# The first message phase of a four-layer graph network: contexts as six passes of high and low parts

## Chip, cores, metric

One core of one Trainium2 chip. The metric is the device time of one execution in microseconds, median of the runs.

## What is computed

64 graphs of 128 nodes with 384 features pass four pre-normalised residual layers. The change lies in the second (`_L1_gnn_ref`), which runs two stages (index j = 0, 1; called A and B, or `first` and `second`) per graph:

```python
u = jnp.einsum('bid,bjd->bij', h, h) / temper
a = jax.nn.softmax(u, axis=-1)
delta = a * adjacency_matrix
attn = delta / (jnp.sum(delta, axis=-1, keepdims=True) + 1e-10)
hl = h @ wl.T + b_l
hs = h @ ws.T + b_s
hr = h @ wr.T + b_r
diag_a = jnp.diagonal(attn, axis1=1, axis2=2)
ctx = einsum('bij,bjd->bid', attn * upper, hl) + diag_a[..., None] * hs + einsum('bij,bjd->bid', attn * lower, hr)
o = (ctx - mean) / jnp.sqrt(var + LN_EPS) * g + beta
return jax.nn.relu(o)
```

Then x = x + result. All inputs are float32.

## The kernel before

Graphs go in pairs (G = 2, 32 pairs); a pair's 256 nodes are T. The layer is one loop over k: `cycle_1` treats stage B of pair k and stage A of pair k+1 together. Each engine has its own list of calls in program order (the functions `cycle_1` in the blocks of TensorE, ScalarE, VectorE and GpSimd, L2090 to L2500); semaphores join them, and an engine that waits holds all that is queued behind on it.

For one stage and pair: TensorE transposes h (L1599) and builds the Gram matrix (`pe_gram`, L1634). ScalarE copies h from PSUM and makes its high part (`act_h`, L1716 to L1723), VectorE the low part (`dve_low_h`, L1777). The three projections (left, right, self) of each graph are `pe_linears`: products of high and low parts, nine passes each (`product`, L111 to L113), through two PSUM banks (`ring`) in turn. VectorE adds the bias to the left and right one on the way to SBUF (`dve_side`, L1832), ScalarE scales the self one (`act_self`, L1741), GpSimd adds its bias (`pool_self_bias` L1941, `pool_add_self` L1949). Softmax: `dve_row_max` L1788, `dve_negate` L1794, `act_exps` L1730, `dve_edges` L1807 (times the adjacency), `dve_diagonal` L1814 to L1825. TensorE transposes delta (`pe_transpose_delta`, L1651) and VectorE writes it with two triangle masks as deltaT (`dve_triangles`, L1841). The context of each graph is two float32 products in one PSUM bank, which the trace shows as two instructions each:

```python
nc.tensor.matmul(self.ctx[:, 0:D], self.ET[:, g, 0, :], self.left[:, g, :], start=True, stop=False)
nc.tensor.matmul(self.ctx[:, 0:D], self.ET[:, g, 1, :], self.right[:, g, :], start=False, stop=True)
```

`dve_scale_context` (L1879) reads it and frees the bank; stats and aggregate follow (L1893, L1899), ScalarE's `act_rstd` (L1762), `dve_normalise` (L1915 for A, L1919 and L1924 for B), and for B `final_relu` and `final_add` on GpSimd (L1974, L1979). The next pair's input norm (L379, L390, L422) is in VectorE's list too. `steps` gives 31 cycles; pair 0 of A runs ahead of them and pair 31 of B behind, among the next phase's first work. `splits1.pool_low` is GpSimd's part in preparing weights (L200).

Of the kernel before, what the change touches and what calls it, by code (L numbers as in the profile page):

```python
# [25 lines left out]
P = 128  # L26
D = 384
# [1389 lines left out]
class StagePlaces:  # L1417
# [15 lines left out]
    def finish(self, core, ctx):  # L1433
# [13 lines left out]
        self.q = sb("q", [P, G])  # L1447


class SidePlaces:  # L1450


    def __init__(self, core, ctx, tag):
        def sb(name, shape):
            return ctx.enter_context(core.nc.sbuf_tensor(f"{tag}_{name}", shape, F32))

        self.left = sb("hl", [P, G, D])
        self.right = sb("hr", [P, G, D])
        self.self_ = sb("hs", [P, G, D])
        self.self_bias = sb("hs_bias", [P, G, D])  # L1460
        self.ET = sb("deltaT", [P, G, 2, P])
# [25 lines left out]
class Stage:  # L1487
# [3 lines left out]
    def __init__(self, core, places, own, kind, weights, biases):  # L1491
# [9 lines left out]
        if kind == 1:  # L1501
            self.left, self.right, self.self_, self.self_bias = own.left, own.right, own.self_, own.self_bias
            self.ET, self.junk, self.sum_e, self.sum_d = own.ET, own.junk, own.sum_e, own.sum_d
            self.diag, self.diag_r, self.row_max, self.shift = own.diag, own.diag_r, own.row_max, own.shift
# [13 lines left out]
        if kind == 1:  # L1518
            self.ET_full = sig("deltaT_full", 1)
            self.ET_ready = sig("deltaT_ready", 1)  # L1520
            self.diag_ready = sig("diag_ready", 1)
# [212 lines left out]
    def act_self(self, act, k, g):  # L1734
# [3 lines left out]
        if g == 0:  # L1738
# [3 lines left out]
                             scale=self.diag_r[:, g:g + 1]).then_inc(self.free[n % 2].sem, 1)  # L1742

# [84 lines left out]
    def dve_side(self, dve, k, g, i):  # L1828
# [3 lines left out]
        self.nc.vector.tensor_tensor((self.left, self.right)[i][:, g, :], self.ring[n % 2][:, 0:D],  # L1832
                                     self.biases[i], ALU.add).then_inc(self.free[n % 2].sem, 1)

    def dve_triangles(self, dve, k):
# [5 lines left out]
        nc.vector.tensor_tensor(self.ET[:, :, :, :], src, mask, ALU.mult).then_inc(self.ET_ready.sem, 1)  # L1841

# [87 lines left out]
    def pool_self(self, pool, k):  # L1930
        self.pool_self_bias(pool, k)
        for g in range(G):
            self.pool_add_self(pool, k, g)

# [679 lines left out]
```

## Time and profile before

| | us |
|---|---|
| median of 3 runs | 3075.21 (3074.77 to 3075.25) |
| profiled execution | 3073.14 |
| its span on the core | 3071.3 |
| granted TensorE clock, mean | 0.994 |

The phase of the change takes about 660 to 1640 us of the span. The views of the trace are read as follows. The busy shares say which engine could bound the time; the table by stretch says the same of one phase. In the lists of instructions in order of time, the first number is the start in us, the second the duration; "x2" means that two instructions that follow each other are merged, and the duration is that of both. The bracket at the end is the engine's idle time ahead of it and what ended it.

### The profile page before, as it was taken

What the parts mean: (1) busy time and instruction counts of PE and PEld (TensorE: products, weight loads), DVE (VectorE), ACT (ScalarE), POOL (GpSimd) and SP (SyncE); (2) the same over time, 40 slices, a digit from 0 to 9 for tenths busy, and PEclk for the clock granted to TensorE, in tenths of its full rate; (3) what the DMA queues carried; (4) which work ended last, traced back from release to release, by engine and by line L of the source; (5) the groups of instructions that cost most, each with busy time, mean ns of one, the idle gap of its engine ahead of it and who ended that gap; (6) DMA issues with size and microseconds to landing.
All of it is one profiled execution on the core that took longest, in us unless ns stands there. A gap on an engine that the chain in (4) does not pass through costs nothing.

```text
span 3071.3 us, 80909 instructions
## 1 busy us (share of the span) xinstructions
PE 3009.5 (98%) x27200; PEld 2775.6 (90%) x27200; DVE 2404.2 (78%) x5044; ACT 1651.2 (54%) x5686; POOL 1072.5 (35%) x1099
## 2 busy tenths in 40 slices
PE   8999999989999999999999999999999989999998
PEld 7999999978999999999988999999999989999997
DVE  7888888876878878877877777777777777777776
ACT  6888888873333333333333333333333348888887
POOL 3333333323434334344443222122222234444443
PEclk9999999999999999999999999999999999999999
DMA  4111111112110111111012111111111111111110
GB/s 150 47 48 43 41 47 46 39 39 80 39 41 29 41 39 36 34 39 40 30 42 70 46 51 51 51 51 48 41 48 51 48 49 53 51 55 53 48 55 33
DMA packets 145230, 149.21 MB, mean 49 GB/s; under 512 B 9744, under 2 KB 142736, under 8 KB 145168
## 3 DMA queue, kind: packets, MB, share of 16 engines
q1 hardware_dynamic: 145168, 148.42, 15.4%
q8 instruction: 35, 0.57, 0.1%
q14 instruction: 27, 0.22, 0.0%
HBM read 98.05 MB, written 50.33 MB: 48 GB/s over the span
## 4 chain that ended last, share of the span: by engine, by line
PE 74%; DVE 1%; ACT 1%; issue 0%; POOL 0%; POOLq 0%; DVEq 0%; ACTq 0%
PE second_ring L111 7%; PE first_ring L111 7%; PE first_ring L112 6%; PE first_ring L113 6%; PE second_ring L113 6%; PE second_ring L112 6%; PE l_front L111 4%; PE l_front L113 3%; PE l_front L112 3%; PE l_back L726 3%; PE first_U L1690 2%; PE second_U L1690 2%; PE l_SO L717 2%; PE l_back L750 2%; PE first_ctx L1703 1%; PE second_U L1634 1%
## 5 line engine op out<-in xcount | busy, mean ns | idle before, releaser
L916 ACT ACTIVATE l_probs<-l_s,l_s_shift 128x128 f32<-128x128 f32 x1536 | 594.7, 396 | 21.6 <-DVE l_s_shift L1092 21.6
L916 ACT ACTIVATION_READ_ACCUMULATOR l_probs<-l_s,l_s_shift 128x1 f32 x1536 | 298.8, 195 | 0.0
L111 PE MATMUL second_ring<-graph_weight_hi,second_hT_hi 128*128 128x384 f32 x768 | 281.8, 367 | 0.3 <-DVE second_hT_lo L1777 0.3
L923 ACT ACTIVATE l_probsT<-l_back 128x512 f32<-128x512 f32 x384 | 217.0, 598 | 105.8 <-PE l_back L726 102.8
L111 PE MATMUL first_ring<-graph_weight_hi,first_hT_hi 128*128 128x384 f32 x768 | 267.2, 348 | 0.7 <-DVE first_hr L1832 0.7
L113 PE MATMUL first_ring<-graph_weight_hi,first_hT_lo 128*128 128x384 f32 x768 | 258.8, 337 | 0.0
L112 PE MATMUL first_ring<-graph_weight_lo,first_hT_hi 128*128 128x384 f32 x768 | 258.7, 337 | 0.0
L113 PE MATMUL second_ring<-graph_weight_hi,second_hT_lo 128*128 128x384 f32 x768 | 257.9, 336 | 0.0
L112 PE MATMUL second_ring<-graph_weight_lo,second_hT_hi 128*128 128x384 f32 x768 | 257.7, 336 | 0.0
L1974 POOL TENSOR_SCALAR second_t<-second_t 128x768 f32<-128x768 f32 x64 | 177.6, 2775 | 221.2 <-DVE second_t L1924 221.2
L1083 DVE TENSOR_TENSOR l_s<-l_SO,l_bias 128x1536 f32<-128x1536 f32 x128 | 224.1, 1751 | 30.1 <-PE l_SO L717 27.1
L726 PE MATMUL l_back<-ident,l_probs 128*128 128x128 f32 x1536 | 214.3, 276 | 12.8 <-DVE l_oT L1143 4.7
L1088 DVE TENSOR_REDUCE l_s_max<-l_s 128x12 f32<-128x1536 f32 x128 | 223.1, 1743 | 2.2
L726 PEld LDWEIGHTS l_back<-ident,l_probs 128*128 128x128 f32 x1536 | 181.2, 142 | 21.7 <-ACT l_probs L916 8.8
L1336 POOL TENSOR_TENSOR l_oT_lo<-l_oT,l_oT_hi 128x384 fp32r<-128x384 f32 x64 | 64.2, 1003 | 344.3 <-ACT l_oT_hi L934 344.3
L111 PE MATMUL first_ring<-first_hT_hi,graph_weight_hi 128*128 128x256 f32 x576 | 178.7, 310 | 3.9 <-DVE first_hT_lo L1777 2.1
L111 PE MATMUL l_front<-l_hT_hi,l_wq_hi 128*128 128x256 f32 x576 | 170.6, 296 | 2.1 <-DVE l_hT_lo L1062 2.1
L111 PE MATMUL l_front<-l_hT_hi,l_wk_hi 128*128 128x256 f32 x576 | 165.4, 287 | 0.2 <-DVE l_wk_lo L192 0.2
L111 PE MATMUL second_ring<-second_hT_hi,graph_weight_hi 128*128 128x256 f32 x576 | 164.2, 285 | 0.0
L113 PE MATMUL l_front<-l_hT_hi,l_wq_lo 128*128 128x256 f32 x576 | 163.4, 284 | 0.0
L112 PE MATMUL l_front<-l_hT_lo,l_wq_hi 128*128 128x256 f32 x576 | 163.3, 284 | 0.0
L112 PE MATMUL l_front<-l_hT_lo,l_wk_hi 128*128 128x256 f32 x576 | 162.8, 283 | 0.0
(220 smaller groups left out, 9548.2 us busy)
## 6 DMA issues: line engine op xcount, KB each, us to landing
x_mid<-x SPq DMA_DIRECT2D x96, 384.0 KB, 2.5
x<-x_mid SPq DMA_DIRECT2D x96, 384.0 KB, 3.2
x<-in_x SPq DMA_DIRECT2D x32, 384.0 KB, 3.2
out<-x SPq DMA_DIRECT2D x32, 384.0 KB, 2.5
l_adj<-in_adj SPq DMA_DIRECT2D x64, 128.0 KB, 2.9
first_adj<-in_adj SPq DMA_DIRECT2D x64, 128.0 KB, 2.5
second_adj<-in_adj SPq DMA_DIRECT2D x64, 128.0 KB, 2.2
first_adjT<-in_adjT SPq DMA_DIRECT2D x32, 128.0 KB, 2.6
```

The source lines that it names most:

```text
L111: nc.tensor.matmul(out, lh, rh, start=c == 0, stop=False)
L112: nc.tensor.matmul(out, lh, rl, start=False, stop=False)
L113: ins = nc.tensor.matmul(out, ll, rh, start=False, stop=c == n - 1)
L717: ins = nc.tensor.matmul(S[:, r, c, :], qT[rows, parity, c, t], kT[rows, parity, c, t], start=True, stop=True)
L726: ins = nc.tensor.transpose(slot[:, r * P:(r + 1) * P], probs[:, g, r, c, :], core.ident[:, :])
L916: ins = nc.scalar.activation(probs[:, g, r, c, :], s[:, g, r, c, :], ACT.Exp, bias=s_shift[:, g, r, c:c + 1], accum_out=s_sum[:, g, c, r:r ...
L923: nc.scalar.activation(probsT[:, g, c].rearrange("p r k -> p (r k)"), back[slot][:, :], ACT.Copy).then_inc(back_free[slot].sem, 1)
L1083: nc.vector.tensor_tensor(s[:, g], S, b[:, None, None, :].to_broadcast([P, R, C, P]), ALU.add).then_inc(s_taken.sem, 1)
L1088: nc.vector.tensor_reduce(s_max[:, g], s[:, g], AX.X, ALU.max).then_inc(max_ready.sem, 1)
L1336: nc.gpsimd.tensor_tensor(oT.lo[:, g], oT_f[:, g], oT.hi[:, g].bitcast(F32), ALU.subtract).then_inc(oT_lo_ready.sem, 1)
L1690: ins = nc.tensor.matmul(self.U[rows, 2 * g * P:2 * (g + 1) * P][:, needed], self.hT_f[:, c, t][:, rows], sides[:, needed], start=c == 0, ...
L1974: ops.tensor_scalar(self.t[:, :, :], self.t[:, :, :], 0.0, 0.0, ALU.max, ALU.add).then_inc(self.relu_done.sem, 1)
```

## The change

In the first message phase alone:

- A context becomes six passes: deltaT (called ET) and the two sides hl and hr are each split into a high part and a low part, and `product` adds high x high, high x low and low x high for both sides.
- ScalarE makes the high parts: `act_side_high`, four a stage and pair (128x384), and `act_delta_t_high`, one (128x512).
- GpSimd makes the sides' low parts: `pool_side_low`, four a stage and pair (128x384). VectorE makes deltaT's low part: `dve_delta_t_low` (128x512).
- TensorE waits for the low parts ahead of a context, and A's two contexts move behind one more block of B's projections each.
- On VectorE, `dve_triangles` of A moves ahead of `dve_negate` and `dve_low_h` of B, `dve_negate` ahead of `dve_low_h`, B's first side right behind its edges, and B's triangles ahead of A's aggregates.
- On ScalarE and GpSimd the new calls stand between the old ones; GpSimd's `final_relu` of pair k-1 now stands between two low parts.

```diff
@@ pe_side_contexts
         if g == 0:
-            pe.wait_ge(self.ET_ready.sem, at(self.ET_ready, k, 1))
-        for n in (2 + 3 * g, 3 + 3 * g):
-            pe.wait_ge(self.free[n % 2].sem, at(self.free[n % 2], k, n // 2 + 1))
+            pe.wait_ge(self.ET_lo_ready.sem, at(self.ET_lo_ready, k, 1))
+        pe.wait_ge(self.side_lo_ready.sem, at(self.side_lo_ready, k, 2 * g + 2))
         pe.wait_ge(self.ctx_free.sem, at(self.ctx_free, k, g))
-        nc.tensor.matmul(self.ctx[:, 0:D], self.ET[:, g, 0, :], self.left[:, g, :], start=True, stop=False)
-        nc.tensor.matmul(self.ctx[:, 0:D], self.ET[:, g, 1, :], self.right[:, g, :], start=False, stop=True
-                         ).then_inc(self.ctx_full.sem, 1)
+        product(nc, self.ctx[:, 0:D], [(self.ET_hi[:, g, i, :], self.ET_lo[:, g, i, :]) for i in range(2)],
+                [(self.side_hi[i][:, g, :], self.side_lo[i][:, g, :]) for i in range(2)]).then_inc(self.ctx_full.sem, 1)
@@ new functions
+    def act_side_high(self, act, k, g, i):
+        n = 2 + 3 * g + i
+        act.wait_ge(self.free[n % 2].sem, at(self.free[n % 2], k, n // 2 + 1))
+        self.nc.scalar.activation(self.side_hi[i][:, g, :], self.sides[i][:, g, :], ACT.Copy
+                                  ).then_inc(self.side_hi_ready.sem, 1)
+    def act_delta_t_high(self, act, k):
+        act.wait_ge(self.ET_ready.sem, at(self.ET_ready, k, 1))
+        self.nc.scalar.activation(self.ET_hi[:, :, :, :], self.ET[:, :, :, :], ACT.Copy
+                                  ).then_inc(self.ET_hi_ready.sem, 1)
+    def dve_delta_t_low(self, dve, k):
+        dve.wait_ge(self.ET_hi_ready.sem, at(self.ET_hi_ready, k, 1))
+        self.nc.vector.tensor_tensor(self.ET_lo[:, :, :, :], self.ET[:, :, :, :],
+                                     self.ET_hi[:, :, :, :].bitcast(F32), ALU.subtract
+                                     ).then_inc(self.ET_lo_ready.sem, 1)
+    def pool_side_low(self, pool, k, g, i):
+        pool.wait_ge(self.side_hi_ready.sem, at(self.side_hi_ready, k, 2 * g + i + 1))
+        self.nc.gpsimd.tensor_tensor(self.side_lo[i][:, g, :], self.sides[i][:, g, :],
+                                     self.side_hi[i][:, g, :].bitcast(F32), ALU.subtract
+                                     ).then_inc(self.side_lo_ready.sem, 1)
@@ TensorE, cycle_1
-                B1.pe_linears(pe, k, 0, (0,))
+                B1.pe_linears(pe, k, 0, (0, 1))
                 A1.pe_context(pe, k + 1, 0)
-                B1.pe_linears(pe, k, 0, (1,))
+                B1.pe_linears(pe, k, 0, (2,))
                 A1.pe_context(pe, k + 1, 1)
-                B1.pe_linears(pe, k, 0, (2,))
@@ ScalarE, cycle_1
                 A1.act_self(act, k + 1, 0)
+                A1.act_side_high(act, k + 1, 0, 0)
+                A1.act_side_high(act, k + 1, 0, 1)
+                A1.act_side_high(act, k + 1, 1, 0)
                 B1.act_exps(act, k)
+                A1.act_delta_t_high(act, k + 1)
+                A1.act_side_high(act, k + 1, 1, 1)
+                A1.act_self(act, k + 1, 1)
                 if more:
                     norm1.act_rstd(act, k + 2)
...
-                A1.act_self(act, k + 1, 1)
...
+                B1.act_side_high(act, k, 0, 0)
+                B1.act_side_high(act, k, 0, 1)
                 B1.act_self(act, k, 0)
-                A1.act_rstd(act, k + 1)
...
+                B1.act_side_high(act, k, 1, 0)
+                B1.act_delta_t_high(act, k)
+                B1.act_side_high(act, k, 1, 1)
+                A1.act_rstd(act, k + 1)
                 B1.act_self(act, k, 1)
@@ VectorE, cycle_1
                 B1.dve_row_max(dve, k)
+                A1.dve_triangles(dve, k + 1)
+                B1.dve_negate(dve, k)
                 B1.dve_low_h(dve, k)
-                B1.dve_negate(dve, k)
-                A1.dve_triangles(dve, k + 1)
                 A1.dve_side(dve, k + 1, 1, 1)
                 B1.dve_edges(dve, k, parity)
+                B1.dve_side(dve, k, 0, 0)
+                A1.dve_delta_t_low(dve, k + 1)
                 B1.dve_diagonal(dve, k)
...
                 A1.dve_scale_context(dve, k + 1, 0)
-                B1.dve_side(dve, k, 0, 0)
...
                 A1.dve_stats(dve, k + 1, 1)
+                B1.dve_triangles(dve, k)
                 A1.dve_aggregate(dve, k + 1, 0)
                 B1.dve_side(dve, k, 1, 1)
                 A1.dve_aggregate(dve, k + 1, 1)
-                B1.dve_triangles(dve, k)
+                B1.dve_delta_t_low(dve, k)
                 A1.dve_normalise(dve, k + 1)
@@ GpSimd, cycle_1
                 A1.pool_self_bias(pool, k + 1)
+                A1.pool_side_low(pool, k + 1, 0, 0)
+                A1.pool_side_low(pool, k + 1, 0, 1)
                 A1.pool_add_self(pool, k + 1, 0)
+                A1.pool_side_low(pool, k + 1, 1, 0)
                 if late:
                     B1.final_relu(pool, nc.gpsimd, k - 1)
+                A1.pool_side_low(pool, k + 1, 1, 1)
                 A1.pool_add_self(pool, k + 1, 1)
                 B1.pool_self_bias(pool, k)
+                B1.pool_side_low(pool, k, 0, 0)
+                B1.pool_side_low(pool, k, 0, 1)
                 B1.pool_add_self(pool, k, 0)
                 if late:
                     B1.final_add(pool, nc.gpsimd, k - 1)
+                B1.pool_side_low(pool, k, 1, 0)
+                B1.pool_side_low(pool, k, 1, 1)
                 B1.pool_add_self(pool, k, 1)
```

The lists for pair 0 of A and pair 31 of B get the same calls.

## Rows read from the trace of the kernel before

**Rows 1.** The page, busy us of each engine.
```profile
PE 3009.5 (98%) x27200; PEld 2775.6 (90%) x27200; DVE 2404.2 (78%) x5044; ACT 1651.2 (54%) x5686; POOL 1072.5 (35%) x1099
```
**Rows 2.** Table by stretch: start:end, length, busy us per engine, clock, DMA.
```profile
680.00:700.00 20.00, 14.86 (x86) 13.62 (x86) 11.53 (x27) 9.86 (x20) 1.95 (x2) 0.74 0.16 48
...
745.00:1600.00 855.00, 854.20 (x4923) 783.09 (x4922) 683.16 (x1864) 278.34 (x784) 358.22 (x300) 1.00 0.12 36
...
1600.00:1620.00 20.00, 18.35 (x134) 17.23 (x136) 14.11 (x37) 6.30 (x17) 6.74 (x8) 1.00 0.14 42
```
**Rows 3.** Two lines' instructions, 745 to 1600 us: ns min/median/max, first and last start.
```profile
L1841 DVE TENSOR_TENSOR first_deltaT<-first_U,triangles x30: 674/677/682, 758.5 to 1583.3; 128x512 f32<-128x512 f32 x30
...
L1777 DVE TENSOR_TENSOR first_hT_lo<-first_hT,first_hT_hi x30: 945/948/950, 745.7 to 1570.6; 128x768 fp32r<-128x768 f32 x30
```
**Rows 4.** TensorE in order of time around one context of A.
```profile
1015.23 0.34 PE L111 MATMUL second_ring<-graph_weight_hi,second_hT_hi 128*128 128x384 f32 x1
...
1016.81 0.81 PE L1666 MATMUL first_ctx<-first_hl,first_deltaT 128*128 128x384 f32 x2
...
1017.81 0.63 PE L111 MATMUL second_ring<-graph_weight_hi,second_hT_hi 128*128 128x384 f32 x1
1018.28 0.34 PE L112 MATMUL second_ring<-graph_weight_lo,second_hT_hi 128*128 128x384 f32 x1
```
**Rows 5.** VectorE in order of time, first half of the same cycle.
```profile
1010.33 2.23 DVE L1924 SCALAR_TENSOR_TENSOR second_t<-second_t,second_rstd,constants 128x384 f32<-128x384 f32 x2
1012.48 0.54 DVE L1832 TENSOR_TENSOR first_hl<-first_ring,constants 128x384 f32<-128x384 f32 x1
...
1013.28 1.11 DVE L1777 TENSOR_TENSOR second_hT_lo<-second_hT,second_hT_hi 128x768 fp32r<-128x768 f32 x1
1014.32 0.15 DVE L1794 TENSOR_SCALAR second_shift<-second_row_max 128x2 f32<-128x2 f32 x1
```
**Rows 6.** GpSimd in order of time in the same cycle.
```profile
1010.83 1.31 POOL L1949 TENSOR_TENSOR first_hs<-first_hs,first_hs_bias 128x384 f32<-128x384 f32 x1
1012.76 2.78 POOL L1974 TENSOR_SCALAR second_t<-second_t 128x768 f32<-128x768 f32 x1 [0.62 <-DVE second_t L1924]
...
1024.44 1.85 POOL L1979 TENSOR_TENSOR x<-x,second_t 128x768 f32 x1
```
**Rows 7.** VectorE in order of time, a window with one instruction of L1924.
```profile
1011.19 1.37 DVE L1924 SCALAR_TENSOR_TENSOR second_t<-second_t,second_rstd,constants 128x384 f32<-128x384 f32 x1
```
**Rows 8.** VectorE and GpSimd in order of time, prologue of the phase.
```profile
710.19 1.43 DVE L1777 TENSOR_TENSOR first_hT_lo<-first_hT,first_hT_hi 128x768 fp32r<-128x768 f32 x1 [0.86 <-ACT first_hT_hi L1723]
...
711.99 2.12 DVE L1794 TENSOR_SCALAR first_shift<-first_row_max 128x2 f32<-128x2 f32 x1
...
710.76 3.33 POOL L200 TENSOR_TENSOR graph_weight_lo<-weight_raw,graph_weight_hi 128x1152 fp32r<-128x1152 f32 x1
```
**Rows 9.** Groups by line: count, busy us, mean ns of one, idle before.
```profile
L1336 POOL TENSOR_TENSOR l_oT_lo<-l_oT,l_oT_hi 128x384 fp32r<-128x384 f32 x64 | 64.2, 1003 | 344.3 <-ACT l_oT_hi L934 344.3
...
L934 ACT ACTIVATE l_oT_hi<-l_oT 128x384 fp32r<-128x384 f32 x64 | 33.7, 526 | 1.5 <-DVE l_oT L1143 1.5
```
**Rows 10.** VectorE in order of time, second half of the same cycle.
```profile
1015.98 0.16 DVE L1814 SCALAR_TENSOR_TENSOR second_q<-second_sum_e,second_sum_d 128x2 f32<-128x2 f32 x1
...
1017.09 1.02 DVE L379 BATCH_NORM_STATS2 in_stats<-x 128x6 f32 x2 [0.18 <-issue]
1018.30 0.62 DVE L1879 SCALAR_TENSOR_TENSOR x<-first_ctx,first_r,first_hs 128x384 f32<-128x384 f32 x1 [0.19 <-PE first_ctx L1667]
...
1024.30 0.56 DVE L1832 TENSOR_TENSOR second_hl<-second_ring,constants 128x384 f32<-128x384 f32 x1 [1.75 <-PE second_ring L113]
...
1027.33 0.87 DVE L1915 TENSOR_SCALAR first_t<-x,first_moments,first_rstd 128x384 f32<-128x384 f32 x2
```
**Rows 11.** ScalarE and TensorE in order of time at the end of the cycle.
```profile
1028.12 0.93 ACT L1716 ACTIVATE first_hT<-first_ring 128x256 f32<-128x256 f32 x3
...
1029.39 1.50 PE L1634 MATMUL first_U<-first_hT 128*128 128x128 f32 x12
```

More of the change, by code:

```diff
@@ L1447, in finish, with sb @@
         self.q = sb("q", [P, G])
+        self.side_hi = [sb(f"{n}_hi", [P, G, D], F32R) for n in ("hl", "hr")]
 class SidePlaces:
     def __init__(self, core, ctx, tag):
[L1454 to L1458, printed above, removed]
+        def sb(name, shape, dt=F32):
+            return ctx.enter_context(core.nc.sbuf_tensor(f"{tag}_{name}", shape, dt))
+        with ExitStack() as inner:
+            whole = lambda name, shape: inner.enter_context(core.nc.sbuf_tensor(f"{tag}_{name}", shape, F32))
+            self.side, self.ET = [whole("hl", [P, G, D]), whole("hr", [P, G, D])], whole("deltaT", [P, G, 2, P])
+        self.side_lo = [sb("hl_lo", [P, G, D], F32R), sb("hr_lo", [P, G, D], F32R)]
+        self.ET_lo = sb("deltaT_lo", [P, G, 2, P], F32R)
         self.self_ = sb("hs", [P, G, D])
         self.self_bias = sb("hs_bias", [P, G, D])
-        self.ET = sb("deltaT", [P, G, 2, P])
+        self.ET_hi = sb("deltaT_hi", [P, G, 2, P], F32R)
         self.junk = sb("junk", [P, G, P])
@@ L1501, in __init__ @@
         if kind == 1:
-            self.left, self.right, self.self_, self.self_bias = own.left, own.right, own.self_, own.self_bias
+            self.self_, self.self_bias = own.self_, own.self_bias
             self.ET, self.junk, self.sum_e, self.sum_d = own.ET, own.junk, own.sum_e, own.sum_d
+            self.sides, self.side_hi, self.side_lo = own.side, places.side_hi, own.side_lo
+            self.ET_hi, self.ET_lo = own.ET_hi, own.ET_lo
             self.diag, self.diag_r, self.row_max, self.shift = own.diag, own.diag_r, own.row_max, own.shift
@@ L1831, in dve_side @@
         dve.wait_ge(self.full[n % 2].sem, at(self.full[n % 2], k, n // 2 + 1))
-        self.nc.vector.tensor_tensor((self.left, self.right)[i][:, g, :], self.ring[n % 2][:, 0:D],
+        self.nc.vector.tensor_tensor(self.sides[i][:, g, :], self.ring[n % 2][:, 0:D],
                                      self.biases[i], ALU.add).then_inc(self.free[n % 2].sem, 1)
@@ L2273, in _ @@
             A1.act_self(act, 0, 0)
+            A1.act_side_high(act, 0, 0, 0)
+            A1.act_side_high(act, 0, 0, 1)
+            A1.act_side_high(act, 0, 1, 0)
+            A1.act_delta_t_high(act, 0)
+            A1.act_side_high(act, 0, 1, 1)
             A1.act_self(act, 0, 1)
@@ L2422, in _ @@
             A1.dve_side(dve, 0, 1, 1)
+            A1.dve_delta_t_low(dve, 0)
             A1.dve_context(dve, 0, 0)
@@ L2453, in _ @@
             B1.dve_side(dve, NP - 1, 1, 1)
+            B1.dve_delta_t_low(dve, NP - 1)
             A2.dve_delta_t(dve, 0, 0)
@@ L2505, in _ @@
             constants1.wait(pool)
-            A1.pool_self(pool, 0)
+            A1.pool_side_low(pool, 0, 0, 0)
+            A1.pool_self_bias(pool, 0)
+            A1.pool_side_low(pool, 0, 0, 1)
+            A1.pool_add_self(pool, 0, 0)
+            A1.pool_side_low(pool, 0, 1, 0)
+            A1.pool_side_low(pool, 0, 1, 1)
+            A1.pool_add_self(pool, 0, 1)
             splits1.pool_low(pool)
```

20 lines of the change are left out of this document (15 added, 5 removed).

## The prediction

> **What bounds the kernel now.** I read the engines' busy shares first [rows 1]: TensorE is busy for 3009.5 of 3071.3 us, VectorE 78%, ScalarE 54%, GpSimd 35%. Then the table by stretch [rows 2], because the change lies in one phase only: from 745 to 1600 us, the steady part of the first message phase, TensorE is busy 854.2 of 855 us at a granted clock of 1.00 (the 2.4 GHz level). Nothing but its own instruction stream sets the time there, so a microsecond taken from that stream counts in full, as long as no wait comes in its place. VectorE is busy 683.2 us and GpSimd 358.2 us of the 855. The period of one step over k follows from the first and last of 30 equal instructions [rows 3]: (1583.3 - 758.5) / 29 = 28.44 us. Per step TensorE then has 28.4 us of work, VectorE 22.7, GpSimd 11.9, ScalarE 9.3.
>
> **What it removes from TensorE.** A context starts at 1016.81; the second projection pass behind it starts at 1018.28 [rows 4]. Nine projection passes from 1015.23 to 1016.81 give 0.1756 us a pass. The old context with its change of number kind thus costs 1.47 - 0.176 = 1.29 us, and six passes of the projections' form (128x128 held, 384 columns streamed) cost 6 x 0.1756 = 1.05 us. That is 0.24 us a context. There are four contexts a step; the B contexts stand between float32 transposes and Gram products, where the change of kind is now paid at both ends, so I take 0.95 us a step rather than 0.97. Over 31 steps this is 29 us, if TensorE never waits.
>
> **What it adds elsewhere.** Per step: ScalarE gets eight copies of 128x384 at 0.53 us [rows 9] and two of 128x512, 0.65 us by size (an estimate from that row), 5.5 us in sum, on an engine that idles two thirds of the time. VectorE gets two subtractions of 128x512, each two thirds of the 0.95 us that a 768-wide one takes alone [rows 3], about 0.6 us. GpSimd gets eight subtractions of 128x384 at 1.00 us [rows 9], 8.0 us: it goes from 11.9 to about 20 of 28 us. No engine is full by this count. No DMA is added or moved.
>
> **What the count leaves out: VectorE and GpSimd exclude each other.** The row to look at is a single VectorE instruction [rows 7]: with two operands in SBUF and 384 columns, it takes 1.37 us where it and its twin take 2.23 us together [rows 5], and its end, 1012.56, is 0.42 us behind the end of GpSimd's addition (1010.83 + 1.31 = 1012.14) [rows 6]. It waited for GpSimd and then ran. The prologue shows the same and its reverse [rows 8]: VectorE's low part (710.19, 1.43 us) ends late behind one GpSimd product of weights, the next GpSimd one is stretched to 3.33 us, and the two-element scaling L1794 takes 2.12 us, until that one ends at 714.09; in the cycle it takes 0.15 us [rows 5]. Reads of PSUM are not held up (L1832 stays at 0.54 us), and GpSimd's max/add pass L1974 holds nobody up for its 2.78 us [rows 6]: L1794 beside it still takes 0.15 us.
> The Trainium skill (SBUF — State Buffer, Who interferes with whom) states this as a rule: a VectorE instruction with two SBUF inputs, or in a two-port mode, and a GpSimd one that reads SBUF exclude each other for a whole instruction, and the later one blocks. The trace agrees for the tensor-tensor work and not for L1974. By that rule this change costs time, without it the engine totals would let it gain.
> So each VectorE instruction with two SBUF operands that meets a stream of GpSimd products waits up to one of them, 0.93 us net of its start, and in such a stream the engines take turns: the four products of L1919 and L1924 alternate with GpSimd's three [rows 5 to 7].
>
> **The step walked through**, in the clock of the cycle shown; the first half up to 1012.48 stays as it is, since GpSimd's third product there is merely a side's low part in place of the addition.
> (a) *Low part of B's h.* After the side at 1012.48, row maximum ends 1013.28 [rows 5], the triangles, moved ahead, take 0.60 net of their start [rows 3], and negate (L1794) is issued at 1013.88. GpSimd runs low part A(0,1) from 1012.5 and the addition to 1014.38. Negate waits 0.5 us. Behind it low part A(1,0), ready since 1013.5, runs to 1015.35; dve_low_h comes after that and takes 1.04 [rows 5]: it ends at 1016.4. TensorE wants it at 1015.23 [rows 4]: a wait of 1.25 us. If VectorE gets the lock twice running, it ends at 1015.5: 0.3 us. I take 0.8, the middle, as no row shows so short an instruction ahead of a waiting pair. Queued behind TensorE's wait is all of B's projection work.
> (b) *A's first context.* B's first projection block now starts near 1016.5. VectorE takes B's first side at 1018.36, issues the low part of deltaT at 1018.83; GpSimd's max/add pass has ended near 1018.15, so low part A(1,1) holds it to 1019.1. It ends 1019.7, wanted at 1019.65: 0.15 us with the signal, for which the old trace's gaps between engines are 0.1 to 0.2 us.
> (c) *A's second context.* It needs the result bank, which dve_scale_context frees. Ahead of that on VectorE stand B's diagonal (1015.98 to 1017.09 in the old cycle), stats (1.02) and the scaling (0.62) [rows 10]. The diagonal waits for GpSimd's addition to 1020.65, then 0.93 + 0.95 + 0.6 gives 1023.1; TensorE wants it at 1022.5: 0.7 us. Without the GpSimd block it would be hidden with 0.2 to spare.
> (d) *B's first context.* side_high of B stands on ScalarE behind norm1.act_rstd, so GpSimd starts B's low parts only near 1024.3 and is then busy without a gap: two low parts, addition, the 1.85 us residual sum [rows 6], two low parts, addition. VectorE reaches the low part of B's deltaT 3.0 us behind its third side from 1024.30 to 1027.33 [rows 10], that is 1026.1 + 3.0; the residual sum holds it until 1029.6, it ends 1030.15, wanted at 1029.8: 0.5 us.
> (e) *B's second context.* dve_normalise, 0.87 us for two [rows 10], alternates with the two low parts (2 x 0.93), so the bank is freed at 1033.45 instead of before 1032.65 when the Gram products end: 0.95 us. The second low part itself ends only at 1032.5.
> The sum of the waits is 0.8 + 0.15 + 0.7 + 0.5 + 0.95 = 3.1 us a step; less 0.95, it is +2.15. Ends: with (a) at 1.25, +2.6; no lock effect, -0.8. **31 steps: +67 us.** The prologue and the hand-over to the next phase add some 2 us: GpSimd's three weight products [rows 8] start behind four more low parts, and their cost is bounded by 4 x 1.0 us above and by nothing below, as TensorE has other waits there. From the profiled execution's own 3073.1 us this gives 3142; the runs' median lies 2.1 us above it, so **3144 us**.
>
> **Rivals.**
> 1. *The waits are covered, the gain comes through* (faster). If GpSimd's products fall beside VectorE's PSUM reads, low_h ends about 1015.0 against 1015.23, the deltaT low part 0.1 ahead of need, and only the Gram wait is left: ScalarE's act_h ended 1029.05 for 1029.39 [rows 11], the context that covers it is 0.24 us shorter, and a copy and act_rstd now stand right before it: 0.15 to 0.5 us. Net -0.45 to -0.8 a step: 3051 to 3063, middle **3057**. For it: GpSimd is idle in 8 of 28 us even then. Against it: the order fixes where its stream lies.
> 2. *Only some of the waits bind.* The five stand one behind another on VectorE, and a wait of TensorE gives VectorE time back before the next. With two or three of them, 1.0 to 2.3 us against 0.95, middle 1.6: 3073 + 31 x 0.65 + 4 = **3097** (3079 to 3119).
> 3. *The passes aren't cheaper.* Six weight loads instead of four could cost more; at 0.215 us a pass the gain is nil. The projection rows with the same shapes speak against it [rows 4]. With rival 1's cover: 3075.
> 4. *The clock.* Between 680 and 700 us TensorE was busy 14.9 of 20 us and the granted clock was 0.74 [rows 2]; between 1600 and 1620, 18.4 of 20 at 1.00. The walk leaves it busy for 27.5 of 30.6 us, near the latter, so I leave the clock full; a mean of 0.95 would add 1.4 us a step, 45 us.
> 5. *Slower, decided at one point:* (a) alone at full price, 1.25 against 0.95, already ends above before: 3073 + 31 x 0.3 = 3082, plus the start. It decides as soon as low_h ends 0.95 us behind 1015.23, with nothing else late.
>
> **Numbers.** Forecast case (most waits bind, 3119 to 3158 by its ends, and 0.6 us a step more for one further GpSimd product, 3178) 0.50; rivals 2 and 5, 0.21; covered, 3057, 0.18; passes dearer or gain and waits even, 0.08; clock, above 3178, 0.03. Range 3060 to 3178: it takes in the milder half of rival 1 and leaves out some 0.15. Faster by over 0.2% (6 us) 0.19, within 0.2% 0.08, slower 0.73; 0.2% is about what a measurement of this kernel can tell from no change.
>
> **What would show it.** The period of L1841's instructions (28.44 before): 30.6 by the forecast, 27.8 by rival 1. TensorE's idle time ahead of its first B projection with releaser second_hT_lo, and ahead of both second contexts with releaser dve_scale_context. L1794, low_h and dve_normalise stretched to 0.6, 1.9 and 1.3 us. The six passes at 0.176 us. The granted clock at 1.00 after 745 us. I am wrong if GpSimd's products take turns otherwise than in [rows 5, 6], or if VectorE reaches the contexts' banks earlier than my walk has it.

## The result, and the profile after

| | before | changed |
|---|---|---|
| median, 5 runs each | 3074.8 us | 3089.9 us |
| ratio | 1 | 1.0053, 95% interval 1.0042 to 1.0064 |
| span of the profiled execution | 3071.3 us | 3089.0 us |
| one step of the loop, steady | 28.44 us | 28.67 us |

The change makes the kernel slower by 15 us; 3144 was forecast, with 3060 to 3178 as its range. The direction was forecast, the size was 70 us against 15. First the page after, engines and clock; the first line answers to [rows 1]:

```profile
PE 3014.9 (98%) x27456; PEld 2816.6 (91%) x27456; DVE 2537.7 (82%) x5108; ACT 1790.4 (58%) x6006; POOL 1375.1 (45%) x1355
```

The table by stretch after, columns as in [rows 2] (the last three numbers are clock, DMA share and GB/s):

```profile
745.00:1615.00 870.00, 857.06 (x5182) 819.66 (x5181) 812.42 (x1928) 411.30 (x1091) 645.63 (x543) 1.00 0.12 36
...
1610.00:1620.00 10.00, 7.11 (x37) 6.67 (x38) 7.02 (x11) 2.71 (x7) 2.56 (x5) 0.66 0.32 92
```

In the first stretch VectorE is busy 93% of the time (80% before) and GpSimd 74% (42% before). TensorE still looks full, and its work did become less; the two can only both hold if it waits in places too short to stand out. The second line is from the end of the phase: there TensorE idles and the granted clock is 0.66. The same instructions as in [rows 3] give the step, (1590.8 - 759.5) / 29 = 28.67 us. The triangles have another place in VectorE's list than before, so the parts of the span are dated by B's Gram product, whose neighbours on TensorE are the same in both kernels, and by an instruction of the next phase:

```profile
L1862 DVE TENSOR_TENSOR first_deltaT<-first_U,triangles x30: 672/675/677, 759.5 to 1590.8; 128x512 f32<-128x512 f32 x30
...
755.04 1.50 PE L1645 MATMUL second_U<-second_hT 128*128 128x128 f32 x12
...
1586.43 1.50 PE L1645 MATMUL second_U<-second_hT 128*128 128x128 f32 x12
...
L1876 DVE TENSOR_TENSOR second_uw<-second_U,second_w x32: 691/692/693, 1671.4 to 2506.9; 128x512 f32<-128x512 f32 x32
```

The same in the kernel before:

```profile
752.93 1.50 PE L1634 MATMUL second_U<-second_hT 128*128 128x128 f32 x12
...
1577.88 1.50 PE L1634 MATMUL second_U<-second_hT 128*128 128x128 f32 x12
...
L1848 DVE TENSOR_TENSOR second_uw<-second_U,second_w x32: 691/692/692, 1655.9 to 2489.6; 128x512 f32<-128x512 f32 x32
```

Laid against each other, the 17.7 us between the two profiled spans divide so:

| from ... to | before | changed | difference |
|---|---|---|---|
| start to B's first steady Gram product | 752.9 | 755.0 | 2.1 |
| to its last (29 steps) | 825.0 | 831.4 | 6.4 |
| to the next phase's first L1876 (L1848 before) | 78.0 | 85.0 | 7.0 |
| to its last L1876 | 833.7 | 835.5 | 1.8 |
| to the end | 581.7 | 582.1 | 0.4 |

So there are two things to explain: why 29 steps lose 6.4 us and not 62, and why the hand-over, for which I had 2 us with the prologue, loses 7. The last two rows lie in phases that the change leaves alone; their 2.2 us stay unexplained.

TensorE after, in order of time, around the contexts of one cycle (the passes of other tiles left out), against [rows 4]:

```profile
1022.71 0.37 PE L111 MATMUL first_ctx<-first_hl_hi,first_deltaT_hi 128*128 128x384 f32 x1
1022.91 0.34 PE L112 MATMUL first_ctx<-first_hl_lo,first_deltaT_hi 128*128 128x384 f32 x1
...
1023.61 0.34 PE L113 MATMUL first_ctx<-first_hr_hi,first_deltaT_lo 128*128 128x384 f32 x1
...
1025.59 0.44 PE L111 MATMUL first_ctx<-first_hl_hi,first_deltaT_hi 128*128 128x384 f32 x1
...
1032.34 0.45 PE L111 MATMUL second_ctx<-second_hl_hi,second_deltaT_hi 128*128 128x384 f32 x1
...
1033.35 0.34 PE L113 MATMUL second_ctx<-second_hr_hi,second_deltaT_lo 128*128 128x384 f32 x1
...
1033.83 1.60 PE L1645 MATMUL first_U<-first_hT 128*128 128x128 f32 x12
...
1035.19 0.42 PE L111 MATMUL second_ctx<-second_hl_hi,second_deltaT_hi 128*128 128x384 f32 x1
```

The passes cost what was forecast: 1022.91 to 1023.61 are four passes, 0.175 us each. What is late is seen in the distances. From A's first to A's second context stand 15 passes, 2.63 us at that rate, and the trace has 2.88. From B's first context to the Gram product stand six, 1.05 us, and the trace has 1.49; from B's second to the transposes behind it, also six, it has 1.15, so that 0.35 us of the first is the Gram product coming late.

VectorE and GpSimd after, in order of time, the half cycle that answers to [rows 5, 6]:

```profile
1017.42 0.68 DVE L1862 TENSOR_TENSOR first_deltaT<-first_U,triangles 128x512 f32<-128x512 f32 x1
1018.02 0.54 DVE L1815 TENSOR_SCALAR second_shift<-second_row_max 128x2 f32<-128x2 f32 x1
...
1018.48 0.94 DVE L1798 TENSOR_TENSOR second_hT_lo<-second_hT,second_hT_hi 128x768 fp32r<-128x768 f32 x1
...
1020.38 0.90 DVE L1828 SCALAR_TENSOR_TENSOR second_delta<-second_e,second_adj 128x128 f32<-128x128 f32 x1
...
1023.17 0.92 DVE L1846 TENSOR_TENSOR second_diag_r<-second_diag,second_r 128x2 f32<-128x2 f32 x1
...
1032.34 2.11 DVE L1943 TENSOR_SCALAR first_t<-x,first_moments,first_rstd 128x384 f32<-128x384 f32 x2
...
1017.53 1.01 POOL L1972 TENSOR_TENSOR first_hs<-first_hs,first_hs_bias 128x384 f32<-128x384 f32 x1
1018.50 1.80 POOL L1978 TENSOR_TENSOR first_hl_lo<-first_hl,first_hl_hi 128x384 fp32r<-128x384 f32 x1
1020.26 2.82 POOL L2004 TENSOR_SCALAR second_t<-second_t 128x768 f32<-128x768 f32 x1
```

Negate (L1815) is blocked as forecast: 0.54 us instead of 0.15, and it ends with GpSimd's addition. But then dve_low_h starts at once, runs its bare 0.94 us, and it is GpSimd's low part that waits (1.80 us instead of 1.0). VectorE had its turn twice running. In all 30 cycles that is so (L1815 0.54 to 0.57 us, low_h 0.944 to 0.947).

### The profile page after: what moved, and what is told of

The parts are those of the page before. It is cut to its first block, busy times and chain, and to the rows that moved or that the text cites. A ratio compares the mean times of both kernels' runs of the same rounds, so it can differ in the third digit from the quotient of the medians.

```text
span 3089.0 us, 82161 instructions
## 1 busy us (share of the span) xinstructions
PE 3014.9 (98%) x27456; PEld 2816.6 (91%) x27456; DVE 2537.7 (82%) x5108; ACT 1790.4 (58%) x6006; POOL 1375.1 (45%) x1355
## 4 chain that ended last, share of the span: by engine, by line
PE 67%; DVE 6%; issue 3%; ACT 1%; DVEq 0%; POOLq 0%; POOL 0%; ACTq 0%
PE second_ring L111 6%; PE first_ring L111 6%; PE second_ring L113 6%; PE first_ring L112 6%; PE first_ring L113 6%; PE second_ring L112 6%; PE l_front L111 4%; PE l_front L113 3%; PE l_front L112 3%; PE l_back L726 3%; PE first_U L1698 2%; PE second_U L1698 2%; PE l_SO L717 2%; PE first_U L1645 2%; PE l_back L750 2%
## 5 line engine op out<-in xcount | busy, mean ns | idle before, releaser
L111 PE MATMUL second_ring<-graph_weight_hi,second_hT_hi 128*128 128x384 f32 x768 | 266.7, 347 | 2.2 <-ACT second_hs L1749 1.0
L2004 POOL TENSOR_SCALAR second_t<-second_t 128x768 f32<-128x768 f32 x64 | 178.7, 2792 | 202.6 <-DVE second_t L1952 202.6
L1989 POOL TENSOR_SCALAR_AFFINE_SELECT first_w<-first_adjT 128x256 f32<-128x256 f32 x32 | 13.7, 429 | 422.7 <-DMA first_adjT<-in_adjT 418.4
L407 POOL TENSOR_TENSOR xhat<-x,in_moments 128x384 f32<-128x384 f32 x124 | 100.2, 829 | 166.2 <-ACT in_rstd L399 155.9
```

The costliest lines, as they stand in the source:

```text
L111: nc.tensor.matmul(out, lh, rh, start=c == 0, stop=False)
L407: nc.gpsimd.tensor_tensor(self.xhat[:, g, :], self.x.graph(k, g), self.moments[:, g, 0:1].to_broadcast([P, D]), ALU.subtract).then_inc(sel ...
L2004: ops.tensor_scalar(self.t[:, :, :], self.t[:, :, :], 0.0, 0.0, ALU.max, ALU.add).then_inc(self.relu_done.sem, 1)
```

## The experiments

The changed kernel is "after" below. Beside these runs the kernel before was at 3072.8 to 3073.7 us; each run is told by its median, its ratio to before, and its step from A's triangles as above.

**The gain alone: six passes without the splits.**

```diff
 # kernel before; left, right and deltaT tiles in the rounded kind
-nc.tensor.matmul(ctx, ET[:, g, 0, :], left[:, g, :], start=True, stop=False)
-nc.tensor.matmul(ctx, ET[:, g, 1, :], right[:, g, :], start=False, stop=True)
+product(nc, ctx, [(ET[:, g, i, :], ET[:, g, i, :]) for i in range(2)],
+        [(side[:, g, :], side[:, g, :]) for side in (left, right)])
```

> The kernel before, with nothing but the contexts changed: six passes of the projections' form over deltaT and sides that VectorE writes in the rounded kind directly, no splitting, no new waits, old order on every engine; the low parts are left out (the high one is read in their place). It prices the passes alone. If six passes cost 6 x 0.176 us against 1.29 us: 28.44 - 0.95 = 27.5 us a step, median 3045 to 3050. If the passes aren't cheaper in their place, or another engine's waits set the step as soon as TensorE is shorter: 3060 to 3075. The Gram product's cover by the context ahead of it shrinks here too: up to 0.1 us a step, 3 us, of that sum.

3051.0 us, 0.9929 (0.9913 to 0.9946), step 27.77. The passes save 0.67 us a step, not 0.95, and 22 us in all. In its cycle A's two contexts give back 0.24 and 0.18 us, B's second 0.13, and B's first 0.12, all of it in the transposes ahead of it. That context itself lasts 1.26 us against 1.29 before and against 1.14 for B's second: ScalarE's act_h ends at 1021.40, and the Gram product starts at 1021.64. So the missing 0.28 us has several parts, and the Gram product's wait is 0.12 of it. Another tenth is that a B context costs 1.14 us even where nothing waits: its first pass, behind float32 work, takes 0.26 us and not 0.175 (from B's second context):

```profile
1022.99 0.42 PE L111 MATMUL second_ctx<-second_hl,second_deltaT 128*128 128x384 f32 x1
1023.25 0.34 PE L112 MATMUL second_ctx<-second_hl,second_deltaT 128*128 128x384 f32 x1
```

**The cost alone: splits, waits and orders with the old number of float32 products.**

```diff
-product(nc, ctx, [(ET_hi, ET_lo) ...], [(side_hi, side_lo) ...])
+for i in range(2):
+    nc.tensor.matmul(ctx, ET_hi[:, g, i, :].bitcast(F32), side_hi[i][:, g, :].bitcast(F32), ...)
```

> The changed kernel with all splitting work, waits and orders kept, but each context as two float32 products over the high parts (the low parts don't enter). It prices the added work and waits alone. If the added waits are TensorE's own idle time that a longer context fills, the run is less than 29 us slower than the changed kernel: 3090 to 3105. If work and waits simply add, 3115 to 3120.

3120.1 us, 1.0153 (1.0136 to 1.0170), step 29.66. 47 us above before, 30 above after. The splitting costs 1.22 us a step here, and the passes bring 0.99 back, more than the 0.67 that they save alone, so gain and cost do not simply add. The splitting's cost hangs on where the contexts lie. Here B's first context waits 0.57 us a step for deltaT's low part, a wait that after doesn't have. That low part takes 1.51 us (median) where the changed kernel has 0.79. It starts as GpSimd's residual sum ends (1039.10 + 1.84), and GpSimd's next low part goes first, at its bare length:

```profile
1040.94 1.52 DVE L1869 TENSOR_TENSOR second_deltaT_lo<-second_deltaT,second_deltaT_hi 128x512 fp32r<-128x512 f32 x1
...
1040.91 0.99 POOL L1980 TENSOR_TENSOR second_hl_lo<-second_hl,second_hl_hi 128x384 fp32r<-128x384 f32 x1
```

**GpSimd's length taken away.**

```diff
-nc.gpsimd.tensor_tensor(side_lo[i][:, g, :], sides[i][:, g, :], side_hi[i][:, g, :].bitcast(F32), ALU.subtract)
+nc.gpsimd.tensor_tensor(side_lo[i][:, g, 0:1], sides[i][:, g, 0:1], side_hi[i][:, g, 0:1].bitcast(F32), ALU.subtract)
```

> The changed kernel, with GpSimd's eight low parts of the sides a step cut to one of their 384 columns (the signals stay) and TensorE reading the high part in the low part's place; the sides' low parts are thus left out. Theory A (GpSimd's full-length subtractions hold VectorE up, and through it TensorE): the step falls from 28.61 us to about 27.7, the median by 25 to 30 us below the changed kernel, to 3060 to 3065, because TensorE's own 27.4 us of work then sets it, with the Gram product still waiting for ScalarE. Theory B (the longer chain of copies and ScalarE's order hold TensorE up, GpSimd doesn't matter): within 5 us of the changed kernel, 3085 to 3090.

3071.5 us, 0.9994 (0.9985 to 1.0004), step 28.25. Of the 39 us between after and the run with passes alone, GpSimd's columns are worth 18. It is between the two theories: 0.42 us a step come back, and 0.48 doesn't. Some 0.3 of that is the Gram product, which still comes late behind act_h: B's first context takes 1.55 us, 1.26 in the run with passes alone. TensorE's waits from 745 to 1590 us in this run (total, times, longest) name it in every cycle:

```profile
PE first_U L1645 <- ACT first_hT L1724: 7.4, 30, 0.3
```

**The Gram wait taken away.**

```diff
 # ScalarE, cycle_1
-B1.act_self(act, k, 1)
 A1.act_h(act, k + 2)
+B1.act_self(act, k, 1)
```

> The changed kernel, with one move on ScalarE: act_h of the next pair ahead of act_self of B's second graph (0.46 us), in each cycle. In the changed kernel the Gram product starts 0.35 us late behind act_h (1.49 us for B's first context against 1.14 for the second). Theory A (the Gram wait is a loss by itself): 0.35 us a step come back, 10 us, 3078 to 3081. Theory B (the Gram wait only hides that VectorE frees the result bank late, at 1034.98 against the Gram's end at 1035.19, since its two normalisations take 2.11 us among GpSimd's low parts): only 0.1 us a step, 3085 to 3089, and B's second context then waits for dve_scale_context. In the run with one-column low parts, where VectorE was early, the Gram wait stood alone at 0.43 us.

3097.7 us, 1.0076 (1.0060 to 1.0093), step 28.91: neither theory had it slower. The wait did go, B's first context lasts 1.15 us again. Of the 0.32 us, 0.22 come back at once at B's second context, which now waits for VectorE's scaling, as theory B has it. And act_self now comes later, and with it GpSimd's addition, which lands ahead of VectorE's low_h of the next pair. The lines of VectorE and GpSimd in order of time:

```profile
1037.39 1.70 DVE L1798 TENSOR_TENSOR first_hT_lo<-first_hT,first_hT_hi 128x768 fp32r<-128x768 f32 x1
...
1037.27 1.01 POOL L1972 TENSOR_TENSOR second_hs<-second_hs,second_hs_bias 128x384 f32<-128x384 f32 x1 [0.54 <-ACT second_hs L1749]
```

1.70 us instead of 1.22 in after; scaling, stats, exponentials and the next act_h follow later, TensorE's next projection block takes 5.07 us on average (4.86 to 5.27) instead of 4.80, and the other stage's Gram product is now held up by ScalarE. A move of 0.46 us on a third engine changed who met whom on GpSimd and VectorE.

**Whose turn it is.** The run that bears on my failed step.

```diff
 # VectorE, cycle_1
 B1.dve_negate(dve, k)
-B1.dve_low_h(dve, k)
 A1.dve_side(dve, k + 1, 1, 1)
+B1.dve_low_h(dve, k)
 B1.dve_edges(dve, k, parity)
```

> The changed kernel, with one swap on VectorE: A's last side (a read of PSUM, 0.46 us net) now stands between B's negate and B's low_h. In the changed kernel negate and low_h follow each other without a gap, low_h starts at once when GpSimd's addition ends, and GpSimd's next low part waits instead (1.80 us). Theory A (taking turns): the gap of 0.46 us lets GpSimd's low part in first, low_h then waits for it and ends 1.0 us later than now, TensorE's first B projection comes 0.9 to 1.0 us later; some of it is made good at A's second context: 0.6 to 1.0 us a step, 3108 to 3120. This is the branch that my walk had counted half. Theory B (no turns, only VectorE's own order): low_h ends 0.46 us later, 0.2 to 0.35 us a step, 3096 to 3101.

3151.8 us, 1.0254 (1.0237 to 1.0272), step 30.73: 62 us above after for one swap of neighbours. VectorE and GpSimd in this run:

```profile
1006.15 0.56 DVE L1815 TENSOR_SCALAR second_shift<-second_row_max 128x2 f32<-128x2 f32 x1
1006.62 0.55 DVE L1853 TENSOR_TENSOR first_hr<-first_ring,constants 128x384 f32<-128x384 f32 x1
1007.09 1.39 DVE L1798 TENSOR_TENSOR second_hT_lo<-second_hT,second_hT_hi 128x768 fp32r<-128x768 f32 x1
...
1011.48 0.97 DVE L1835 SCALAR_TENSOR_TENSOR second_q<-second_sum_e,second_sum_d 128x2 f32<-128x2 f32 x1
...
1012.58 1.09 DVE L1838 SCALAR_TENSOR_TENSOR second_junk<-second_delta,ident 128x128 f32<-128x128 f32 x1
...
1005.67 1.01 POOL L1972 TENSOR_TENSOR first_hs<-first_hs,first_hs_bias 128x384 f32<-128x384 f32 x1
1006.64 1.02 POOL L1978 TENSOR_TENSOR first_hl_lo<-first_hl,first_hl_hi 128x384 fp32r<-128x384 f32 x1
1007.63 3.48 POOL L2004 TENSOR_SCALAR second_t<-second_t 128x768 f32<-128x768 f32 x1
...
1011.09 1.34 POOL L1978 TENSOR_TENSOR first_hr_lo<-first_hr,first_hr_hi 128x384 fp32r<-128x384 f32 x1
1012.39 1.13 POOL L1972 TENSOR_TENSOR first_hs<-first_hs,first_hs_bias 128x384 f32<-128x384 f32 x1
```

The PSUM read in between leaves the way free, GpSimd's low part takes it at 1006.64, and low_h runs only when that one has ended at 1007.66. Counted from negate, GpSimd is where it was (its low part A(1,1) starts 4.94 us behind it, 5.03 in after), and VectorE's diagonal comes 0.9 us later (5.33 us behind it, 4.39 in after). So the low part A(1,1) and the addition now meet B's diagonal (0.97 and 1.09 us for two instructions of 0.15 and 0.28), and the scaling that frees A's bank is late. TensorE's waits from 745 to 1530 us:

```profile
PE first_ctx L111 <- DVE x L1907: 31.5, 25, 1.3
PE second_ring L111 <- DVE second_hT_lo L1798: 22.6, 25, 1.0
```

These are the places (a) and (c) of my walk. The two blocks of TensorE's that end there are 1.06 and 1.40 us longer than in the run with passes alone, where I had 1.25 at full price and 0.7. The median is 3152, and my walk with (a) at full price gives 3158, but that is mostly luck: (d) is 0.1 us here as in after and (e) nothing, where I had 1.45 for the two.

**The same swap without GpSimd's length.** The edit of the run before and that of the one-column low parts together.

> The kernel of e10 (A's last side between negate and low_h), with GpSimd's low parts cut to one column as in e1; the sides' low parts are left out. e10 cost 62 us against the changed kernel, e1 gave 18. Theory A (e10's cost is GpSimd's full-length low part taking the turn): with nothing long to take it, the swap costs only low_h's own 0.46 us of delay, of which TensorE's need leaves 0.1 to 0.4 us a step: 3074 to 3085, that is 3 to 13 us above e1. Theory B (e10 cost 62 us by VectorE's order itself, through the side's and the edges' places): it keeps most of it, 3115 to 3135.

3078.2 us, 1.0019 (1.0009 to 1.0028), step 28.44: 7 us above the one-column run. So 55 of the 62 us are GpSimd's subtractions in VectorE's way, and 7 are VectorE's order itself. This shows the cause that the last run alone only suggested.

**GpSimd relieved of its longest instruction.**

```diff
 # ScalarE, behind A1.act_side_high(act, k + 1, 1, 0); B1.final_relu leaves GpSimd's list
+nc.scalar.activation(t[:, :, :], t[:, :, :], ACT.Relu).then_inc(relu_done.sem, 1)
```

> The changed kernel, with B's max/add pass over the result (final_relu, 2.79 us on GpSimd) as one Relu on ScalarE (some 0.84 us by the 768-wide copies), behind A's third side_high. Theory A (GpSimd's length of stream sets where VectorE's waits lie): GpSimd falls from 21 to 18 us a step, its low parts for B come earlier and leave dve_normalise free: 0.2 to 0.4 us a step, 3077 to 3083. Theory B (that pass was the one GpSimd instruction that let VectorE work beside it, and low parts now stand beside B's edges and diagonal instead): no gain or a loss, 3087 to 3095.

3095.4 us, 1.0069 (1.0052 to 1.0086), step 28.85: slower with 2.8 us a step less on GpSimd, theory B. VectorE's low part of A's deltaT and GpSimd's two in that run:

```profile
1023.59 1.21 DVE L1867 TENSOR_TENSOR first_deltaT_lo<-first_deltaT,first_deltaT_hi 128x512 fp32r<-128x512 f32 x1
...
1022.27 1.01 POOL L1978 TENSOR_TENSOR first_hr_lo<-first_hr,first_hr_hi 128x384 fp32r<-128x384 f32 x1 [0.23 <-ACT first_hr_hi L1756]
1023.24 1.01 POOL L1972 TENSOR_TENSOR first_hs<-first_hs,first_hs_bias 128x384 f32<-128x384 f32 x1
```

In after that low part took 0.68 us beside the long pass L2004. ScalarE's new work isn't what holds it here, as deltaT's high part was done at 1021.67. So the pass acted as a shield: for most of it GpSimd lets VectorE through.

**The two moves on VectorE undone, one at a time.**

```diff
 # first: B's first side back behind A's scaling
 B1.dve_edges(dve, k, parity)
-B1.dve_side(dve, k, 0, 0)
...
 A1.dve_scale_context(dve, k + 1, 0)
+B1.dve_side(dve, k, 0, 0)
```

> The changed kernel, with B's first side on VectorE back in its old place behind A's first dve_scale_context, all else as changed. B's third projection needs the bank that this side frees, and now comes right behind A's first context. So it should wait from the end of that context for VectorE's start (0.28), the scaling (0.54), the side (0.55) and the signal (0.14): some 1.3 to 1.5 us of idle TensorE a step, less what it makes good of the waits behind it (0.25 us at A's second context): 1.0 to 1.3 us a step, 3120 to 3130. If the place didn't matter: within 5 us of the changed kernel.

3123.4 us, 1.0159 (1.0142 to 1.0176), step 29.79, as expected. TensorE's waits from 745 to 1590 us:

```profile
PE second_ring L111 <- DVE second_hl L1853: 34.2, 28, 1.3
PE first_U L1645 <- ACT first_hT L1724: 7.7, 29, 0.3
```

The move is no ornament: it pays for A's context having moved behind B's second projection.

```diff
 # second: triangles and negate back behind low_h
-A1.dve_triangles(dve, k + 1)
-B1.dve_negate(dve, k)
 B1.dve_low_h(dve, k)
+B1.dve_negate(dve, k)
+A1.dve_triangles(dve, k + 1)
```

> The changed kernel, with A's triangles and B's negate on VectorE back behind B's low_h, the old order. If the move of the triangles is what makes TensorE's first B projection late (0.11 us behind low_h in the changed kernel), 0.1 us a step comes back, 3 us, at most; if deltaT's copies then end too late for A's first context (now free), the step gets longer by 0.2 to 0.6 us, 6 to 18 us, 3095 to 3107. My theory of turns has low_h take its turn before GpSimd's addition, negate blocked behind it for 0.9 us, and deltaT's low part no later than now, since it stands behind B's first side anyway: within 4 us of the changed kernel.

3086.6 us, 1.0042 (1.0028 to 1.0056), step 28.54. By its interval it is no different from after; by the step, 0.13 us faster, about the 0.11 us that low_h was late. The move of the triangles brings nothing.

**The hand-over.** Its lines in after, in order of time, last of the 31 cycles, VectorE, GpSimd and TensorE:

```profile
1605.56 1.93 DVE L1867 TENSOR_TENSOR second_deltaT_lo<-second_deltaT,second_deltaT_hi 128x512 fp32r<-128x512 f32 x1
1607.42 2.23 DVE L1943 TENSOR_SCALAR first_t<-x,first_moments,first_rstd 128x384 f32<-128x384 f32 x2
1609.58 2.14 DVE L192 TENSOR_TENSOR graph_weight_lo<-weight_raw,graph_weight_hi 128x1152 fp32r<-128x1152 f32 x1
1611.64 0.60 DVE L1907 SCALAR_TENSOR_TENSOR x<-second_ctx,second_r,second_hs 128x384 f32<-128x384 f32 x1
...
1605.10 1.85 POOL L2009 TENSOR_TENSOR x<-x,second_t 128x768 f32<-128x768 f32 x1
...
1612.39 0.66 PE L111 MATMUL second_ctx<-second_hl_hi,second_deltaT_hi 128*128 128x384 f32 x1 [3.52 <-DVE x L1907]
1612.85 0.52 PE L112 MATMUL second_ctx<-second_hl_lo,second_deltaT_hi 128*128 128x384 f32 x1
1613.17 0.52 PE L113 MATMUL second_ctx<-second_hl_hi,second_deltaT_lo 128*128 128x384 f32 x1
```

Three VectorE instructions in a row wait for GpSimd and delay the scaling; TensorE idles 3.52 us, and the passes behind it come every 0.32 us instead of 0.175: the granted clock is 0.50 from 1612.3 to 1616 us, the 1.2 GHz level.

```diff
 # VectorE, last cycle: splits2.dve_low(0, 1)
-ahead of B1.dve_scale_context(dve, k, 0)
+behind B1.dve_scale_context(dve, k, 1)
```

> The changed kernel, with one move in the last of the 31 cycles: VectorE's low part of the next phase's first weights goes from ahead of B's two scalings of the context to behind them. In the changed kernel that instruction takes 2.14 us behind a GpSimd one and TensorE then waits 3.52 us for the result bank, at 1609 to 1612 us, after which the granted clock drops to 0.66 between 1610 and 1620. Theory A (the hand-over's loss is that one queue place): TensorE's wait falls to about 1.4 us, the clock stays at 1.00 and the run gains 3 to 6 us: 3084 to 3087. Theory B (the low part is needed just as late by the next phase, so the wait only moves): within 1 us of the changed kernel.

3087.4 us, 1.0049 (1.0032 to 1.0065). The wait for the scaling fell to 1.5 us, a new one of 1.6 us for the weights' low part (L192) came behind it, and the clock over 1610 to 1620 was 0.86. So 3.1 of the 3.5 us of waiting had moved and not gone, and from B's last Gram product to the next phase are 83.7 us (85.0 in after). The direction is theory A's; the interval doesn't tell it from after.

```diff
 # low_h first and the weights' low part later, as above, and on ScalarE, last cycle
-splits2.act_high(act, 0, 2), (2, 3) ahead of B's side_high
+splits2.act_high(act, 0, 3) behind A2.act_h(act, 0)
```

> The changed kernel with what the single runs gave back, together: low_h ahead of negate and the triangles (3 us by itself), and in the last of the 31 cycles VectorE's low part of the next phase's weights behind B's scalings (2.5 us by itself) and ScalarE's three high parts of these weights behind act_h, so that B's side and deltaT copies don't stand behind 1.1 us copies (1.0 us of waiting on act_self, and the late deltaT low part). If they add: 3080 to 3083. If the hand-over's wait only moves on to the next phase's first product, whose weights' low part now comes later still: 3084 to 3087. In neither case faster than the kernel before.

3083.7 us, 1.0033 (1.0020 to 1.0045), step 28.55, and 81.1 us from B's last Gram product to the next phase (85.0 in after, 78.0 before). The granted clock was 1.00 from 1590 to 1630 us. It lies at the edge between the two expectations, some 6 us below after, and still above before.

**A faster version that computes less exactly.** The runs point at where the time is: the passes save 0.67 us a step, and making the low parts costs more. Without the low parts:

```diff
 # kernel before; only the kind of three tiles changes, the two matmul lines stay
-self.left, self.right, self.ET: F32
+self.left, self.right, self.ET: F32R
```

> The kernel before with the contexts as one pass per side over the rounded (high) parts alone, two passes a context instead of six; VectorE writes deltaT and the sides in the rounded kind directly, nothing is split and no engine gets new work. The low parts are left out, so it computes the contexts less exactly than both kernels. Two passes are 0.35 us against 1.29. In the six-pass run without splits B's first context kept 1.26 us because the Gram product waits for ScalarE's act_h. If that wait stays, three contexts gain 0.94 us each and one nothing: 28.44 - 2.8 = 25.6 us a step, median 2983 to 2993. If TensorE stays the bound throughout: 24.7 us, 2955 to 2965. If VectorE's 22.7 us of work and its waits set the step: over 26.5 us, 3010 or more.

2992.4 us, 0.9739 (0.9723 to 0.9755), step 25.88: 81 us below before, in the first expected interval. The Gram product's wait for act_h is there as expected; TensorE's waits from 745 to 1530 us:

```profile
PE first_U L1634 <- ACT first_hT L1716: 19.6, 29, 0.7
```

It isn't the same computation to the same exactness, since the contexts lose the low parts of deltaT and of both sides; whether that is allowed is a question for who uses it, not for the clock.

## Why the prediction was right in direction and wrong in size

- *The price of a pass.* Right: 0.175 us.
- *The gain of a step.* Mis-sized: 0.95 forecast, 0.67 measured by the run with passes alone. Of the missing 0.28 us, 0.12 is the Gram wait. I had counted it only in the first rival, though it comes with the shorter context and not with the covered case; it belonged to every case. Another 0.1 is the change of number kind at B's contexts, for which I had taken 0.02.
- *VectorE and GpSimd exclude each other.* Right. Beside the run with passes alone, after loses 0.90 us a step; the one-column run gives 0.42 of that back, 18 us in all, so GpSimd's length is about half of the steady cost. Of the swap's 62 us it is 55. Engine totals would have said 29 us faster.
- *Step (a), and the turn it rests on.* This is the first step that failed. I took the middle, 0.8 us, between "VectorE gets the lock twice running" and "GpSimd first". It was VectorE in every cycle, at 0.11 us. My reading is this: in [rows 5 to 7] each instruction is long, so the other engine's request is already there when one ends; here negate ended with GpSimd's addition, and low_h followed before GpSimd's next request. The trace doesn't show the requests. What the runs show is that a gap of one PSUM read between the two reverses the turn.
- *Steps (b) and (c)* hang on that turn, and I had walked them as if (a) had gone to GpSimd, though I took half its price. With VectorE first, (b) is 0.07 us and (c) 0.23: only the last small instruction of the diagonal was held (0.92 us), not all of it. With GpSimd first, (c) is 1.4 us, twice what I had. So the 0.8 and the 0.7 us belong to no branch.
- *Steps (d) and (e)* failed whichever way the turn goes: 0.5 and 0.95 us forecast, 0.1 and nothing measured, in after and in the run with the swap alike. VectorE did reach the low part of B's deltaT 3.0 us behind its third side, as walked (1031.50 and 1028.53), but it was held 0.1 us there and not 0.5, and dve_normalise took 2.11 us, not the 2.73 of my walk. What was left of (e) lay under the Gram wait, which I had left out: the run with act_h moved, where that wait is gone, shows 0.22 us for it.
- *The sum of the waits* was 3.1 us a step by the walk. Measured, the change costs 0.90 us a step beside the passes alone, and 0.90 less 0.67 is the step's 0.23, where I had 3.1 less 0.95. 31 steps of 1.92 us less and 7 us more for the prologue and the hand-over bring the forecast 3144 to 3091.
- *The direction* was right in part by luck: of the 17.7 us only 6.4 come from the steps that the walk was about, and 9.1 from the prologue and the hand-over, for which I had 2.
- *Prologue and hand-over.* 2 us forecast, 9.1 measured (2.1 and 7.0). I had looked at GpSimd's three weight products and not at the last cycle, where VectorE and ScalarE carry weight splits (1.3 and 1.1 us each) in the same queues, and where the granted clock fell to 0.66 over 10 us once TensorE had idled.
- *Rival 2*, that a wait of TensorE gives VectorE time back and only some waits bind, comes nearest by its number: 3079 to 3119 and measured 3090. Its terms were 1.0 to 2.3 us of waits against 0.95; both are smaller, 0.90 against 0.67.
- *Rival 4, the clock.* No part in the steady loop (1.00). At the hand-over it fell to 0.66 over 10 us.

What stays open: how much of the hand-over's 7 us is the clock and how much the waits. The runs that shortened the wait changed both; with the clock at 1.00 throughout, the last of them still had 3.1 of the 7. Open is also the rest of the 0.48 us a step that the one-column run doesn't give back, some 0.2 beside the Gram product.

## What to carry to other kernels

Before work is put on GpSimd because it has room, list VectorE's instructions with two SBUF operands beside it: what counts is not the sum of busy time but which of the two asks first, and one PSUM read between two of VectorE's instructions was worth 62 us here. If such a turn is uncertain, walk each branch through to the end of the cycle and give two times with a chance each; a mean price for the first step and one path for the rest describes no case: the branches came to 3090 and 3152. And when the critical engine's instruction is made shorter, ask what it covered: 0.12 us of the 0.95 a step was cover for a wait for another engine.

## What the runs showed that I had not expected

- GpSimd's 768-wide max/add pass, of which I had written that it holds nobody up, holds VectorE up in its first part: the second edge product at 1020.38 took 0.90 us instead of 0.28 behind its start at 1020.26, and in the run with the swap the pass itself was stretched to 3.48 us by a low_h that was running. For the other two microseconds it lets VectorE through. The 1.11 us of low_h in [rows 5], against 0.95 alone, fits that.
- Less work on GpSimd, with that pass on ScalarE, made the kernel 5 us slower.
- Moving a 0.46 us instruction of ScalarE, away from the wait it caused, cost 8 us by way of GpSimd and VectorE.
